# Rolling the image loop: 24 written-out steps become 6 passes of a hardware loop over 4 steps

## The chip, the cores and the metric

The kernel runs on one core of one Trainium2 chip. The metric is the time of the program on the device in microseconds, as a median of several executions. One execution was also profiled; all rows below come from it.

## What is computed

The program is a one-layer vision tower for 32 images of 256 x 256 pixels with 3 channels.

```python
h = tok(x, scharr)                       # grey image, two 3x3 Scharr filters, |.|, mean: 256 rows of 256
h = concat([cls_tok, h], axis=1)         # 257 tokens of 256 per image
h = h + attn(layernorm(h), W1, b1, W2, b2, gamma, beta)
h = h + ffn(layernorm(h), r1_w, r1_b, r2_w, w_up, w_down, a_up, a_down)
# attn: u, v, q, k = split(silu(x @ W1 + b1)); 16 heads of 16; silu(q @ k.T) / S; (av * u) normalised, @ W2 + b2
# ffn : router over statistics and x, top 2 of 32 experts with a capacity of 321 tokens, silu(gate) * up, down;
#       plus 16 small added experts, two routed experts to each
```

The change concerns only the first large stage, which computes tok, attn and the first part of the router for each image.

## The kernel before

The program has six stages that follow one another: setup; the **image stage**; a short stage for the class tokens; the routing; the slot table; and the **expert stage** with 32 experts.

In the image stage each engine (TensorE `pe`, ScalarE `act`, VectorE `dve`, GpSimd `pool`, SyncE `sp`) has a function `body(n, r)` that issues all of that engine's work for one step n, with r = n % 4 to choose buffers. A step works on five images at once, as a software pipeline written out by hand: the convolution of image a = n + 2, the projections of b = n + 1, scores and weighted sums of c = n, output projection and second norm of d = n - 1, router of e = n - 2, and the grey sum of image n + 3. `has(m)` leaves out what lies outside of the 32 images, and is true for a value that is not a Python integer.

Every order between engines is kept by semaphores that only count up. Each wait is for a number that depends on the image, for instance

```python
pe.wait_ge(qk_act, 2 * m + 2)
wait(pe, attn, 8 * m + 2 * t)
```

`bank_free(pe, n, unit)` emits the wait for whoever last read one of two PSUM banks that fourteen units of a step share in turn. The function `steps(eng, body)` calls `body` for n = -3 to NB + 1, which is 37 steps, all written out: each wait has a constant as its value, each address is a constant.

Per step TensorE runs, in this order: transposes B0, scores 0, convolution A0, class scores E, scores 1, transposes back D0 and D1, statistics G0, projection of q B1, router, weighted 0, transposes D2, scores 2, A1, D3, weighted 1, projection of k B2, scores 3, projections of u and v B3, weighted 2, B4, transposes D4, weighted 3. The line of scores is L500, of weighted L516, of plain transposes L451, of the products in three terms (`mm3`) L197 to L199. On VectorE the bias addition of B3 and B4 is L767, the turned low parts L744, the sum of the two edges L754, the product y L758.

The expert stage has a hardware loop already (`expert_steps`, L1498): experts -1 to 3 written out, then 12 passes over two experts, then the rest written out. In it the helper `wait` is L191, the low split of the weights L1694 and L1695, the last gate L1680.

Of the kernel before, what the change touches and what calls it, by code (L numbers as in the profile page):

```python
# [112 lines left out]
def build(nc, x, cls_rows, w1, b1uv, b1qk, w2, b2, gb, taps, r1w, r1s, r1b, r2w, wexp, consts, out,  # L113
          NB=32, CAP=321):
# [8 lines left out]
    with ctx:  # L123
# [273 lines left out]
        def steps(eng, body):  # L397


            for n in range(-3, NB + 2):  # L400
                body(n, n % 4)


# [29 lines left out]
        def _(pe):  # L433
# [124 lines left out]
            def body(n, r):  # L558
# [48 lines left out]
                if has(c):  # L607
                    weighted(n, r, c, 3)

            steps(pe, body)  # L610

        @block.scalar
        def _(act):
            def body(n, r):
# [102 lines left out]
                if has(c):  # L717
                    av_copy(3)

            steps(act, body)  # L720

        @block.vector
        def _(dve):
# [23 lines left out]
            def body(n, r):  # L747
# [98 lines left out]
                if has(c):  # L846
                    dve.wait_ge(av_out, 4 * c + 4)
                    mine = clsav[:, :, c] if isinstance(c, int) else clsav[:, :, bass.ds(c, 1)].rearrange("p t o -> p (t o)")
                    nc.vector.tensor_copy(mine, avs[:, :, R]).then_inc(cls_kept, 1)

            steps(dve, body)

        @block.gpsimd
# [977 lines left out]
```

## Time and profile before

| | |
|---|---|
| time, median of 3 runs | 1625.85 us (1623.82 to 1627.63) |
| the profiled execution | 1625.85 us, its span 1623.8 us |
| TensorE matmuls busy | 1372.5 us, 85% of the span |
| TensorE weight loads busy | 1070.7 us, 66% |
| VectorE busy | 1069.5 us, 66% |
| ScalarE busy | 893.4 us, 55% |
| GpSimd busy | 420.6 us, 26% |
| mean granted TensorE clock | 0.915 |

A share is an average over stages that have different limits, so it says little about one stage: the image stage lies roughly between 60 and 890 us, the experts between 1100 and 1620 us. Busy time doesn't count register, branch, semaphore and DMA-issuing instructions, although they are in the trace under the name of the engine with a q (TensorE's stand under PEldq). Instruction fetches are in the table of DMA queues with the kind "instruction".

### The profile page before, as it was taken

The page shows a single profiled execution, that of the slowest core. Times are in us where ns is not written, and L with a number is a line of the kernel's source. Part 1 is how long each engine was busy: PE and PEld are TensorE (multiplying, and loading weights), DVE is VectorE, ACT ScalarE, POOL GpSimd, SP SyncE. Part 2 cuts the span into 40 slices and gives each one's busy share as a digit, 9 for nine tenths or more (in the row PEclk, how much of TensorE's full clock was granted, in tenths as well). Part 3 has the DMA queues.
Part 4 walks back from the last instruction along what each step waited for, and adds up shares of the span by engine and source line. Part 5 has one row for each costly group of instructions (what it writes and reads, how often), then busy time and mean ns, then how long its engine had stood idle before and what let it go on. Part 6 is the DMA issues. An engine that isn't in the chain of part 4 may idle for free. (4 is left out here: it accounts for less than half of the span.)

```text
span 1623.8 us, 32944 instructions
## 1 busy us (share of the span) xinstructions
PE 1372.5 (85%) x12125; PEld 1070.7 (66%) x12125; DVE 1069.5 (66%) x2947; ACT 893.4 (55%) x1594; POOL 420.6 (26%) x370
## 2 busy tenths in 40 slices
PE   2399999999999999999995813347999999999996
PEld 1256666666666666666663713236999999999996
DVE  3246666666666666666655297785777778777773
ACT  0177677677677676776662215434545555555552
POOL 0002212212112122122111000003545555555453
PEclk9599999999999999999997555577999999999998
DMA  3433434424434334244101331004656556565552
GB/s 119 132 90 98 129 86 109 128 74 122 112 82 130 103 91 129 80 115 128 50 31 36 109 82 1 1 0 129 182 144 188 146 181 183 144 191 163 164 157 25
DMA packets 128702, 177.27 MB, mean 109 GB/s; under 512 B 19966, under 2 KB 116996, under 8 KB 124484
## 3 DMA queue, kind: packets, MB, share of 16 engines
q1 hardware_dynamic: 111172, 154.38, 31.2%
q0 software_dynamic: 17408, 21.25, 7.7%
q8 instruction: 78, 1.28, 0.3%
q14 instruction: 44, 0.36, 0.1%
HBM read 134.17 MB, written 41.41 MB: 108 GB/s over the span
## 5 line engine op out<-in xcount | busy, mean ns | idle before, releaser
L621 ACT ACTIVATE at<-ps_s 128x1024 f32<-128x1024 f32 x256 | 248.8, 1027 | 42.2 <-PE ps_s L500 42.2
L197 PE MATMUL ps_s<-xet,whi 128*128 128x322 f32 x640 | 206.8, 323 | 18.0 <-issue 11.0
L1773 POOL DMA_INDIRECT out_rows<-ye,slot_token x96 | 151.3, 1576 | 227.4 <-ACT ye L1631 217.8
L198 PE MATMUL ps_s<-xet,wlo 128*128 128x322 f32 x640 | 201.0, 314 | 0.0
L199 PE MATMUL ps_s<-xet,whi 128*128 128x322 f32 x640 | 199.6, 312 | 0.0
L1600 ACT ACTIVATE sg<-ps_s 128x322 f32<-128x322 f32 x160 | 70.6, 441 | 170.5 <-PE ps_s L199 134.5
L1695 DVE TENSOR_TENSOR wlo<-raw,whi 128x640 fp32r<-128x640 f32 x192 | 156.9, 818 | 1.3 <-ACT whi L1610 1.3
L500 PE MATMUL ps_s<-q,k 32*128 32x256 f32 x2048 | 146.6, 400 | 4.6 <-ACT at L621 1.4
L197 PEld LDWEIGHTS ps_s<-xet,whi 128*128 128x128 f32 x640 | 122.3, 191 | 26.1 <-issue 26.1
L197 PE MATMUL ps_av<-whi,hs 128*128 128x256 f32 (+1 forms) x480 | 135.2, 282 | 2.9 <-DVE wlo L1695 2.9
L516 PE MATMUL ps_av<-at,uv 128*16 128x257 f32 x2048 | 136.0, 383 | 0.3 <-ACT at L679 0.3
L199 PE MATMUL ps_av<-wlo,hs 128*128 128x256 f32 (+1 forms) x480 | 135.3, 282 | 0.0
L198 PE MATMUL ps_av<-whi,hs 128*128 128x256 f32 (+1 forms) x480 | 135.1, 281 | 0.0
L199 PEld LDWEIGHTS ps_s<-xet,whi 128*128 128x128 f32 x640 | 122.4, 191 | 0.0
L198 PEld LDWEIGHTS ps_s<-xet,wlo 128*128 128x128 f32 x640 | 122.3, 191 | 0.0
L1757 POOL DMA_INDIRECT xe<-token_rows,slot_token x96 | 112.0, 1166 | 31.7 <-issue 28.7
L500 PEld LDWEIGHTS ps_s<-q,k 32*128 32x128 f32 x2048 | 92.5, 184 | 38.5 <-ACT at L621 20.0
L1678 DVE TENSOR_TENSOR hm<-ps_s,sg 128x322 f32<-128x322 f32 x128 | 63.2, 494 | 74.7 <-ACT sg L1600 51.9
L857 POOL TENSOR_TENSOR rsz<-vez,n 128x2 f32<-128x2 f32 x32 | 31.0, 970 | 276.7 <-DVE vez L734 276.7
L1610 ACT ACTIVATE whi<-raw 128x640 fp32r<-128x640 f32 x128 | 93.5, 732 | 11.9 <-PEq L1454 11.9
L441 PE MATMUL ps_f<-halo,band 108*32 108x256 f32 x1024 | 70.8, 396 | 26.3 <-DMA halo<-gray_dram 25.3
L197 PE MATMUL ps_f<-xt,w1s 128*128 128x256 f32 x256 | 78.8, 308 | 10.6 <-DVE y L758 9.2
(355 smaller groups left out, 3365.1 us busy)
## 6 DMA issues: line engine op xcount, KB each, us to landing
raw<-in_wexp SPq DMA_DIRECT2D x32, 1280.0 KB, 6.2
halo<-gray_dram SPq DMA_DIRECT2D x96, 288.0 KB
xb<-in_x SPq DMA_DIRECT2D x64, 384.0 KB, 4.7
raw<-in_wexp SPq DMA_DIRECT2D x32, 640.0 KB
gray_dram<-g SPq DMA_DIRECT2D x32, 256.0 KB, 3.1
out_rows<-h SPq DMA_DIRECT2D x64, 128.0 KB, 6.5
token_rows<-xf SPq DMA_DIRECT2D x64, 128.0 KB, 3.7
pre_dram<-pre SPq DMA_DIRECT2D x32, 128.0 KB, 4.8
```

Source lines behind the costliest of these rows:

```text
L197: nc.tensor.matmul(o, lh, rh, start=first, stop=False)
L198: nc.tensor.matmul(o, ll, rh, start=False, stop=False)
L199: return nc.tensor.matmul(o, lh, rl, start=False, stop=last)
L441: last = nc.tensor.matmul(bank(unit)[32 * j:32 * j + 32, 256 * f:256 * f + 256], band[:, f, :], halo[r % 2][:, 4 * hf + j, :], start=True, ...
L500: last = nc.tensor.matmul(ps_s[j // 2][:, j % 2, kt, :], k2[r % 2][32 * j:32 * j + 32, e, a, kt * 128:kt * 128 + 128], q2[r % 2][32 * j:32 ...
L516: last = nc.tensor.matmul(o[32 * j:32 * j + 16, 0:R + 1], uv[r % 2][:, kt, 256 + h * 16:256 + h * 16 + 16], at[:, t, j, kt, 0:R + 1], star ...
L621: nc.scalar.activation(at[:, t, 2 * i:2 * i + 2, :, 0:R].rearrange("p j k q -> p (j k) q"), ps_s[i][:, :, :, :].rearrange("p j k q -> p (j ...
L1600: nc.scalar.activation(sg[b][:, :], ps_s[b][:, 0, :, :].rearrange("p k q -> p (k q)")[:, 0:CW], ACT.Silu).then_inc(gate_act, 1)
L1610: nc.scalar.activation(whi[r][:, lo:hi], raw[r][:, lo:hi], ACT.Copy).then_inc(w_hi_up, 1)
L1695: nc.vector.tensor_tensor(wlo[r][:, lo:hi], raw[r][:, lo:hi], whi[r][:, lo:hi].bitcast(f32), ALU.subtract).then_inc(done, 1)
L1757: nc.gpsimd.indirect_dma_start(out=xe[r][0:w, st, :], out_offset=None, in_=token_rows, in_offset=bass.IndirectOffsetOnAxis(ap=slot_token[0 ...
L1773: nc.gpsimd.indirect_dma_start(out=out, out_offset=bass.IndirectOffsetOnAxis(ap=slot_token[0:w, 3 * m + st:3 * m + st + 1], axis=0), in_=y ...
```

## The change

`steps` writes out n = -3 to 2, then runs n = 3 to 26 as six passes of a hardware loop with four steps in its body, then writes out n = 27 to 33. In the loop n is `i * 4 + (3 + k)`, a value held in a register, and r is the constant `(3 + k) % 4`. `body` and all that it calls are unchanged; waits and addresses which depend on n are now worked out on each engine's sequencer. Every engine has its own loop; no barrier stands between passes.

```diff
         def steps(eng, body):
 
 
-            for n in range(-3, NB + 2):
+            n0, per = 3, 4
+            loops = max(0, (NB - 4 - n0) // per)
+            for n in range(-3, n0):
+                body(n, n % 4)
+            if loops > 0:
+                with eng.Fori(0, loops) as i:
+                    for k in range(per):
+                        body(i * per + (n0 + k), (n0 + k) % 4)
+            for n in range(n0 + per * loops, NB + 2):
                 body(n, n % 4)
```

## Rows read from the trace of the kernel before

**Rows 1.** Table of windows: us, then busy us (instructions) of PE, PEld, DVE, ACT, POOL.

```profile
400.00:800.00 400.00, 392.46 (x4105) 252.72 (x4103) 263.64 (x907) 283.25 (x500) 77.69 (x81) 1.00 0.38 103
1205.00:1540.00 335.00, 326.75 (x2410) 321.07 (x2409) 261.29 (x562) 176.86 (x347) 178.01 (x131) 1.00 0.59 172
```

**Rows 2.** One line, 400 to 800 us, once a step: duration min/median/max, first and last start.

```profile
L691 ACT ACTIVATE pre<-ps_f x16: 384/384/384, 411.9 to 783.9; 128x256 f32<-128x256 f32 x16
```

**Rows 3.** Waits of TensorE, 400 to 800 us: total, times, longest.

```profile
PE ps_f L197 <- DVE y L758: 4.8, 16, 0.3
```

**Rows 4.** TensorE in order of time: start us, us.

```profile
504.56 1.15 PE L500 MATMUL ps_s<-q,k 32*128 32x256 f32 x16
...
524.48 1.06 PE L516 MATMUL ps_av<-at,uv 128*16 128x257 f32 x16
525.60 0.63 PE L451 MATMUL ps_f<-cst,xn 128*128 128x128 f32 x4
```

**Rows 5.** VectorE in order of time, around a step's edge.

```profile
521.57 0.69 DVE L767 TENSOR_TENSOR uvp<-ps_f,b1uv_sb 128x512 f32<-128x512 f32 x1 [0.97 <-PE ps_f L199]
...
524.11 0.68 DVE L831 TENSOR_REDUCE stats<-xf 128x2 f32<-128x512 f32 x1
...
524.77 0.68 DVE L767 TENSOR_TENSOR uvp<-ps_f,b1uv_sb 128x512 f32<-128x512 f32 x1
...
529.83 0.42 DVE L754 TENSOR_TENSOR h<-edge 128x256 f32<-128x256 f32 x1 [1.70 <-ACT edge L628]
```

**Rows 6.** The expert loop's own line, 1205 to 1540 us (a q marks an engine's sequencer).

```profile
L1498 DVEq FUSED_REGOPS  x11: 85/85/85, 1205.2 to 1514.5; - x11
...
L1498 PEldq COMPARE_BRANCH  x10: 207/208/220, 1231.6 to 1510.1; - x10
L1498 PEldq FUSED_REGOPS  x10: 59/59/59, 1231.9 to 1510.3; - x10
```

**Rows 7.** One line, 500 to 525 us: TensorE's wait behind a score group.

```profile
L524 PEldq EVENT_SEMAPHORE  x1: 51/51/51, 504.6 to 504.6; - x1
```

**Rows 8.** Two lines, whole run: register instructions of the wait helper and of split_lo.

```profile
L191 PEldq ALU_OP  x96: 32/32/36, 1173.8 to 1539.4; - x96
...
L191 PEldq FUSED_REGOPS  x48: 37/40/51, 1170.5 to 1530.8; - x48
...
L1694 DVEq FUSED_REGOPS  x48: 46/46/71, 1174.9 to 1536.3; - x48
```

**Rows 9.** One line of VectorE, experts in the loop, then written out.

```profile
L1680 DVE SCALAR_TENSOR_TENSOR hm<-ps_s,sg x21: 493/494/495, 1219.2 to 1528.6; 128x322 f32<-128x322 f32 x21
...
L1680 DVE SCALAR_TENSOR_TENSOR hm<-ps_s,sg x4: 493/494/494, 1544.0 to 1590.0; 128x322 f32<-128x322 f32 x4
```

**Rows 10.** Waits of SP, 400 to 600 us.

```profile
SPq L896 <- DVE g L796: 123.8, 8, 15.6
```

**Rows 11.** Two lines, 400 to 800 us: TensorE's own wait instructions.

```profile
L191 PEldq EVENT_SEMAPHORE  x81: 51/51/51, 401.6 to 798.4; - x81
...
L420 PEldq EVENT_SEMAPHORE  x114: 51/51/51, 401.5 to 799.0; - x114
```

**Rows 12.** DMA queues, 400 to 800 us: packets, MB, share of 16 engines.

```profile
q8 instruction: 33, 0.54, 0.6%
q14 instruction: 17, 0.14, 0.1%
```

**Rows 13.** DMA queues, 1205 to 1540 us, all that moved anything.

```profile
q1 hardware_dynamic: 6330, 43.20, 33.1%
q0 software_dynamic: 11745, 14.43, 25.6%
q14 instruction: 1, 0.01, 0.0%
```

**Rows 14.** DMA issues of the whole run: KB each, us to landing.

```profile
out_rows<-h SPq DMA_DIRECT2D x1, 32.0 KB, 1.5
...
token_rows<-meta SPq DMA_DIRECT2D x1, 0.4 KB, 6.0
```

## The prediction

> **What bounds the kernel now.** I read the stages first, in the table of windows: between 400 and 800 us, inside the image stage, matmuls cover 392.46 of 400 us at full clock, DVE 264, ACT 283, POOL 78 [rows 1]. TensorE is the bound there. One ACT instruction that occurs once per step runs 16 times from 411.9 to 783.9 us: (783.9 - 411.9) / 15 = 24.80 us per step [rows 2]. The expert stage (1205 to 1540 us) is TensorE's too, 326.75 of 335 us.
>
> Next the waits of TensorE alone. The only one listed in those 400 us is 0.3 us per step on VectorE's y [rows 3]. In the order of time there are two more short spots around a step's edge [rows 4]: the last group of a step (L516, 16 matmuls) runs 524.48 to 525.54, the next step's transposes (L451) start at 525.60, so 0.06 us idle. VectorE's rows say what they wait for: the second bias add (L767) runs 524.77 to 525.45 and frees the bank [rows 5]. It sits behind an unbroken run of VectorE work that starts at 521.57. So VectorE has no slack ahead of that point, and much slack after it: it idles 1.70 us before L754 at 529.83 [rows 5].
>
> **The change part by part.** Steps 3 to 26 (24 of 37) become 6 passes of a loop over 4 steps. No matmul, activation, vector instruction or transfer is added, removed or reordered; r takes the same values. Three things are new.
>
> *1. A loop end on each engine.* The expert stage already has such a loop, so its price is in the trace [rows 6]: on TensorE's sequencer a branch (208 ns) and a fused register instruction (59 ns), on VectorE the same register instruction takes 85 ns. Is it covered? TensorE's sequencer runs ahead of its array. L524 is a wait that stands behind the 16 matmuls of L500; it executes at 504.6 [rows 7], while those matmuls run from 504.56 to 505.71 [rows 4]. So a group of 16 is handed over almost as it starts, and the sequencer is about 1 us ahead at its end. At the step's edge that gives 525.60 - 524.6 = 1.0 us of cover for 0.3 us of loop end. VectorE meets its own loop end some 2.4 us ahead of L754; whatever it loses there up to 1.70 us goes into the idle before L754 [rows 5]. Cost 0 on both. If cover were gone: 0.3 x 5 = 1.5 us.
>
> *2. Register arithmetic for waits and addresses.* A wait for a constant becomes a wait for 4i + c, times a factor. In the expert loop TensorE executes at the wait helper alone 96 + 48 register instructions in 12 passes, 32 to 40 ns each, and VectorE 48 fused ones at L1694 alone [rows 8]. They are one for each distinct value, not one for each wait. Counting distinct values in the four bodies I get about 65 for TensorE, 56 for ACT, 41 for VectorE a pass. What did they cost the experts? L1680 runs 21 times from 1219.2 to 1528.6 in the loop: 309.4 / 20 = 15.47 us; written out, 4 times from 1544.0 to 1590.0: 46.0 / 3 = 15.33 [rows 9]. So 0.14 us per expert. That is the upper neighbour for a step of images. The lower end is nothing: in the run of VectorE work that ends at L767, the new value would be worked out while L831 (0.68 us) runs [rows 5], and TensorE's fall under its 1 us lead. Nearer to nothing, since VectorE needs some 10 new values a step against some 17 an expert: I take 0.05 us x 24 = 1.2 us (0 to 0.14 x 24 = 3.4).
> SP needs address arithmetic for 11 transfers a step. It waits 123.8 / 8 = 15.5 us a step for g [rows 10]; hidden. ACT and POOL are busy 283 and 78 of 400 us and TensorE waits for neither [rows 1, 3].
>
> *3. Instruction fetch at the loop's return.* TensorE executed 4105 + 4103 matmuls and loads [rows 1] and about 195 wait instructions in those 400 us [rows 11], and 33 instruction packets of 16 KB arrived [rows 12]: 8403 / 33 = 255 instructions per packet, so one packet of 256 for every 256 executed. In 1205 to 1540 us there is no packet of that queue at all, though 10 loop returns happened [rows 13]: a loop body of some 470 instructions (15.47 us x 2 x 4819 / 335 matmuls and loads, 445, plus waits and register instructions) is kept. Code behind the program counter is therefore retained, but no row shows how much. The new body is 400 / 24.80 = 16.1 steps for 8403, so 521 a step, 2084 for four, plus about 65: some 2150 instructions, 8.4 packets, 4.5 times the expert loop. Does it still fit? The rows bound that only from below (470 fit). I take it that it doesn't, so each of the 5 returns waits for a packet from memory. The price: a packet's time is 0.6% of 16 x 400 us = 38 us over 33, 1.16 us [rows 12]; the time around it is bounded by the smallest lone transfers, 32 KB in 1.5 us and 0.4 KB in 6.0 us behind others [rows 14]. Taking the 1.5 us row less the little that 32 KB need, 1.4 + 1.16 = about 2.5 us (up to 7.2). Less 1.0 us of lead: 1.5 us per return, 7.5 us in all (0 to 31). It isn't recovered later, as TensorE has no idle to give back. ACT, VectorE, SP share another instruction queue with 17 packets of 8 KB in 400 us; their bodies (about 250 and 300 instructions) are shorter, their misses would fall into the same pause or into VectorE's 1.70 us.
>
> One rule speaks against the change. The Trainium skill (Runtime: NRT & Kernel Launch, "Instruction fetch mechanics") says that a taken branch to a page outside the current window makes the engine stall for a DMA of that page, and that full unrolling is preferred for that reason. It puts that window at two pages; this trace shows no stall or packet at a loop of nearly that length on TensorE, and doesn't show the limit. Another page of the Trainium skill (Advanced Engine Details and Errata, "ISA Cache") gives 128 KB for TensorE, which at 16 KB per 256 instructions would be 2048; by that the body of 2150 misses on every return, by a window of more than 2150 the change would cost only the register part.
>
> Sum, against the profiled execution's 1625.85 us (its span 1623.8, and equal to the median): 0 + 1.2 + 7.5 = +8.7, so 1634.5 us. What could be saved is nearly nothing: packets that no longer come took none of TensorE's time, since the step is 24.80 us with them arriving.
>
> **The rivals.**
> A. The fetch is hidden or not needed (the window holds the body, or a miss is under 1.0 us). For: no miss anywhere in the trace. Against: the body is 4.5 times the loop that was retained. Time: +1.2, range 0 to 3.4: 1625.9 to 1629.3, about 1627.
> B. A return costs far more, because several packets have to come first, or because ACT and VectorE miss as well, one after the other. For: transfers behind others take 6.0 us [rows 14]; against: the queues are quiet at a step's edge. At 3 to 6.2 us a return: +16 to +32, 1642 to 1658.
> C. No miss, but register arithmetic stands in the unhidden run on VectorE. At the dearest register instruction of VectorE (0.085 us, [rows 6]), two of them a step make 0.17 x 24 = +4.1: 1630. The experts' 0.14 speaks for it.
> D. Faster. A wait that is now an instruction of its own (51 ns on TensorE, 12 a step [rows 11]) can be attached to a matmul once its value is in a register. Two places a step where TensorE waits just in time are in [rows 3, 4]; if those and a third were each released 51 ns sooner: 0.15 x 24 = -3.7, 1622.2 us. It decides only if three places gain and no return is missed. Against: the experts take longer in their loop than written out, not shorter [rows 9].
>
> **How the numbers follow.** A measurement here tells from no change what is over 0.2%, 3.25 us. Forecast (misses of 0.8 to 3 us after the lead, +4 to +16 us): 0.53. A 0.24, B 0.12, C 0.05, D 0.06. Slower by over 0.2%: forecast, B and C, 0.70; within: A, 0.24; faster: 0.06. The range runs from 1625.5, which takes in all of A, to 1650, which takes in the forecast's whole span and half of B; outside are D and the rest of B, about 0.12. The forecast's own range is 1630 to 1642.
>
> **What the changed kernel's profile would show.** Steps of 24.80 to 24.90 us within a pass, and every fourth from the loop's start longer by about 1.5 us, five times; there TensorE idle before L451 (by its new line) for "issue" or its sequencer, and an instruction packet of 16 KB landing in that idle. Right for A: equal steps. Still about 33 TensorE packets per 400 us if the body doesn't fit, none after the first pass if it does. Right for step 2: register instructions near 16 a step on TensorE, and the y wait still 0.3 us. I am wrong if packets stop coming inside the loop, if they keep coming but returns show no idle, or if the steps inside a pass all grow by more than 0.14 us.

## The result, and the profile after: 1.7% slower, at both of the places that were priced

| | before | after |
|---|---|---|
| time, median of 4 runs on the same chip | 1625.21 us (1623.82 to 1627.63) | 1652.75 us (1651.79 to 1653.08) |
| ratio | 1 | 1.0167, 95% interval 1.0151 to 1.0181 |
| span of the profiled execution | 1623.8 us | 1652.6 us |

The kernel became 27.5 us slower. The forecast was 1634.5 us, its range ended at 1650. The direction was right, the size was not: three times the forecast loss.

In the changed kernel `steps` has its loop at L405, and every line of the image stage behind it is 8 higher (L500 is L508, L451 is L459, L516 is L524, L526 is L534, L767 is L775, L691 is L699). First the step's length. This is the line that occurs once a step, over nearly the whole image stage, before and then after:

```profile
L691 ACT ACTIVATE pre<-ps_f x24: 384/384/384, 188.7 to 759.1; 128x256 f32<-128x256 f32 x24
```
```profile
L699 ACT ACTIVATE pre<-ps_f x22: 385/386/389, 189.8 to 737.2; 128x256 f32<-128x256 f32 x22
```

Before: (759.1 - 188.7) / 23 = 24.80 us. After: 547.4 / 21 = 26.07 us. The starts of L699 one by one split this. Steps inside a pass last 25.19 to 25.27 us, about 25.22 in the mean, so +0.42 on each of 24 steps, 10 us. The five steps with a return of the loop last 28.36, 29.35, 27.84, 28.95 and 29.24 us, which over 25.21 is 3.15, 4.14, 2.63, 3.74 and 4.03, 17.7 us together. 10 + 17.7 = 27.7, and 27.5 were measured. So there are two losses, and both need a cause.

The waits of TensorE give both their place. Changed kernel, 180 to 800 us: what waited for what, us in total, times, longest (waits under 0.15 us are left out of such rows):

```profile
PE ps_f L459 <- issue: 14.4, 5, 3.1
PE ps_f L197 <- DVE y L766: 7.1, 24, 0.3
PE ps_f L534 <- issue: 5.0, 20, 0.3
PE ps_f L459 <- DVE uvp L775: 1.1, 7, 0.2
PE ps_s L508 <- ACT at L629: 0.6, 2, 0.3
```

Before, only the y row was there, with the same 0.3 us a step [rows 3]. New are five idle spots of nearly 3 us before a step's first transposes (L459), and one of 0.25 us a step before L534, the first matmul of "transposes back D0"; the last two rows come to 1.7 us together. "issue" means that nothing in the trace was awaited: the engine's own sequencer was late.

**The returns.** The loop's own line in the changed kernel (a q marks a sequencer; duration minimum/median/maximum in ns):

```profile
L405 PEldq COMPARE_BRANCH  x6: 82/3457/3799, 253.7 to 775.8; - x6
L405 POOLq COMPARE_BRANCH  x6: 40/45/53, 254.2 to 776.3; - x6
...
L405 ACTq COMPARE_BRANCH  x6: 40/45/45, 254.8 to 776.9; - x6
...
L405 DVEq COMPARE_BRANCH  x6: 50/56/69, 255.8 to 777.9; - x6
```

TensorE's branch took 208 ns in the expert loop [rows 6]. Here five taken ones take 3.80, 3.74, 3.33, 3.31 and 3.59 us, the last, not taken, 82 ns. The other four engines' branches stay at 40 to 69 ns. The DMA queues of 400 to 800 us, and of 566 to 571 us around one return:

```profile
q8 instruction: 37, 0.61, 0.6%
```
```profile
q8 instruction: 2, 0.03, 2.4%
```

TensorE's packets still come, 37 in 400 us where there were 33: ten for each pass of 2135 instructions, so more than one for every 256. q14, which had 17 packets before [rows 12], has no row now, so the other engines' bodies are kept. The return itself, TensorE in order of time (start, us; in brackets the idle time and what ended it), and below it an ordinary step's edge:

```profile
566.13 1.06 PE L524 MATMUL ps_av<-at,uv 128*16 128x257 f32 x16
569.84 0.65 PE L459 MATMUL ps_f<-cst,xn 128*128 128x128 f32 x4 [2.64 <-issue]
570.42 2.09 PE L508 MATMUL ps_s<-q,k 32*128 32x256 f32 x16
...
596.29 0.63 PE L459 MATMUL ps_f<-cst,xn 128*128 128x128 f32 x4
596.85 1.15 PE L508 MATMUL ps_s<-q,k 32*128 32x256 f32 x16
```

Two things show. The pause is 2.64 us (3.14, 3.07, 2.66, 2.64, 2.92 over the five returns, sum 14.4). And the same 16 matmuls of L508 take 2.09 us behind the pause against 1.15. The table of windows says why (us, busy us of PE, PEld, DVE, ACT, POOL, then the granted clock), for the first 4 us behind each return:

```profile
257.80:262.00 4.20, 3.91 (x52) 2.36 (x56) 0.69 (x1) 2.90 (x5) 0.00 (x0) 1.00 0.01 4
361.70:366.00 4.30, 4.25 (x40) 2.47 (x44) 0.69 (x1) 1.96 (x3) 0.00 (x0) 0.60 0.01 4
466.30:470.00 3.70, 3.59 (x48) 2.05 (x48) 0.69 (x1) 2.35 (x3) 0.00 (x0) 1.00 0.02 4
569.80:574.00 4.20, 4.16 (x36) 2.42 (x40) 0.69 (x1) 1.93 (x3) 0.00 (x0) 0.59 0.02 4
674.70:679.00 4.30, 4.24 (x44) 2.31 (x46) 0.69 (x1) 2.86 (x4) 0.00 (x0) 0.68 0.01 4
```

Three of the five pauses were followed by 3.4 us at half clock (1.2 instead of 2.4 GHz). These are the three dear ones: a step's excess less its pause is 0.0, 1.1, 0.0, 1.1 and 1.1 us over the five returns, so the clock adds 1.1 us where it falls.

The packets' own times split the branch. In each of the five exactly one 16 KB packet lies inside it: it starts 0.94 to 1.39 us after the branch began, takes 0.88 to 1.39 us, and the branch ends 1.33 to 1.50 us after it. The next packet starts only after the branch.

**The steps inside a pass.** D0's first matmul waits for ScalarE's class scores `cls_s`. Before, then after:

```profile
505.14 0.38 ACT L675 ACTIVATE cls_s<-ps_f 64x256 fp32r<-64x256 f32 x1
...
505.64 0.50 PE L526 MATMUL ps_f<-vc,cls_s 64*128 64x512 f32 x1
```
```profile
600.63 0.39 ACT L683 ACTIVATE cls_s<-ps_f 64x256 fp32r<-64x256 f32 x1
...
601.45 0.49 PE L534 MATMUL ps_f<-vc,cls_s 64*128 64x512 f32 x1 [0.24 <-issue]
```

ScalarE is done at 505.52, TensorE starts 0.12 us later; in the changed kernel ScalarE is done at 601.02, TensorE starts 0.43 us later. These are the 0.31 us. What TensorE's sequencer does in them (start in us, ns, operation, line, semaphores waited for; the listing of all its instructions, not a view of the page):

```
601.050   36 ALU_OP           L191  waits S[128]   <- cls_act, the late one
601.152   36 ALU_OP           L531  waits S[133]
601.248   51 EVENT_SEMAPHORE  L532  waits S[129]
601.354   37 FUSED_REGOPS     L428  waits S[133]
601.441  183 LDWEIGHTS        L534  waits S[112]
```

The wait for cls_act is the first in program order. With constants it was attached to the weight load itself (S[128] at 505.638), and the other waits had been done in two instructions of their own at 504.64 and 505.04, while L500 ran. With values in registers, three of the five waits listed are carried by a register instruction that works out a later wait's value, and one by an instruction of its own. So the late wait stands first, and four sequencer instructions, 0.1 us apart, start only once it has come true. The same happens on VectorE ahead of B3's bias: a register instruction carries the wait for `uv_ps`, and the bias starts 0.085 us after it (592.179 and 592.264); that bias starts the unbroken run of VectorE work which ends in the second bias (L775 at 595.46), and the second bias frees the bank for L459, whose idle grew from 0.06 to about 0.15 us. The two places make 0.31 + 0.08 = 0.39 of the 0.42 us.

### The profile page after: what moved, and what is told of

Read it like the earlier page. It is cut to its first block and busy times, and to the rows that moved or that the text cites. A ratio compares the mean times of both kernels' runs of the same rounds, so it can differ in the third digit from the quotient of the medians.

```text
span 1652.6 us, 34121 instructions
## 1 busy us (share of the span) xinstructions
PE 1379.8 (83%) x12125; PEld 1073.6 (65%) x12125; DVE 1071.2 (65%) x2947; ACT 893.9 (54%) x1594; POOL 423.9 (26%) x370
## 5 line engine op out<-in xcount | busy, mean ns | idle before, releaser
L508 PE MATMUL ps_s<-q,k 32*128 32x256 f32 x2048 | 148.6, 404 | 4.6 <-ACT at L629 2.0
L524 PE MATMUL ps_av<-at,uv 128*16 128x257 f32 x2048 | 136.0, 383 | 0.3 <-ACT at L687 0.3
L508 PEld LDWEIGHTS ps_s<-q,k 32*128 32x128 f32 x2048 | 93.5, 186 | 38.8 <-ACT at L629 19.4
```

Source lines behind the costliest of these rows:

```text
L508: last = nc.tensor.matmul(ps_s[j // 2][:, j % 2, kt, :], k2[r % 2][32 * j:32 * j + 32, e, a, kt * 128:kt * 128 + 128], q2[r % 2][32 * j:32 ...
L524: last = nc.tensor.matmul(o[32 * j:32 * j + 16, 0:R + 1], uv[r % 2][:, kt, 256 + h * 16:256 + h * 16 + 16], at[:, t, j, kt, 0:R + 1], star ...
```

## The experiments

Two theories. **Mine**: the returns are TensorE's fetch alone (its body has 2135 instructions, more than it keeps) and the rest is the order of waits on TensorE and, less, VectorE. **Rival**: both losses are the loops' as such, through the work of every engine's sequencer or through all engines missing together. Each run has the kernel before beside it on the same chip (medians 1624.8 to 1625.3 us).

### Passes of two steps on TensorE alone

```diff
-        def steps(eng, body):
+        def steps(eng, body, per=4):
...
+            loops = max(0, (NB - 4 - n0) // 4) * 4 // per
...
-            steps(pe, body)
+            steps(pe, body, 2)
```

> TensorE alone loops over 2 steps (12 passes, a body of about 1080 instructions), the other engines over 4 as in the changed kernel. Theory (the 3.3 to 3.8 us at each of five returns is a refetch because 2150 instructions are not kept): the eleven returns of TensorE cost nothing, no instruction packet of 16 KB comes between the first passes and the loop's end, steps of 25.2 us throughout, 1652.75 - 17.7 = 1635 us. Rival (a return of this loop costs about 3.5 us whatever its length): eleven of them, 1652.75 + 6 x 3.5 = 1674 us.

1633.41 us (1632.67 to 1635.53), ratio 1.0047 (1.0032 to 1.0063). TensorE's body now has 1071 instructions. Its branches (11 returns), its packets from 180 to 780 us (49 in the kernel before), its waits and the once-a-step line:

```profile
L405 PEldq COMPARE_BRANCH  x12: 76/208/242, 202.3 to 756.5; - x12
```
```profile
q8 instruction: 4, 0.07, 0.0%
```
```profile
PE ps_f L197 <- DVE y L766: 7.2, 24, 0.3
PE ps_f L534 <- issue: 5.6, 23, 0.3
PE ps_f L459 <- DVE uvp L775: 0.6, 4, 0.2
```
```profile
L699 ACT ACTIVATE pre<-ps_f x23: 385/385/386, 188.8 to 743.0; 128x256 f32<-128x256 f32 x23
```

More than twice the returns, and all 3 us pauses are gone, with 19.3 of the 27.5 us (17.7 were expected). Only TensorE's loop was changed, so the rival of all engines missing together is out as well. The step is 554.2 / 22 = 25.19 us, the same as inside a pass before: the second loss has nothing to do with the returns.

### The class scores' wait behind the other waits

The kernel of the last experiment, and in it:

```diff
                 bank_free(pe, n, u)
+                if c is not None and has(c):
+                    pe.wait_ge(cls_act, c + 1)
                 nc.tensor.matmul(bank(u)[:, :], cls_s[...
...
                     score(n, r, c, 1)
-                    pe.wait_ge(cls_act, c + 1)
                     wait(pe, av_out, 4 * c)
```

> As the run with TensorE's pass of 2, and TensorE's wait for the class activation (true last) is written behind the four waits that stood behind it, directly ahead of the matmul. Theory (four sequencer instructions in a row stand behind the release of that wait): the 0.31 us at D0 goes to under 0.1, 24 x 0.25 to 0.31 = 6 to 7.5 us less than that run, 1628 to 1629 us. Rival (register waits cost at each wait alike, about 16 a step): no more than 1 us less.

1626.3 us (1624.89 to 1630.82), ratio 1.0006 (0.9997 to 1.0015). Waits of TensorE and the once-a-step line:

```profile
PE ps_f L197 <- DVE y L769: 7.2, 24, 0.3
PE ps_f L459 <- DVE uvp L778: 1.4, 9, 0.2
```
```profile
L702 ACT ACTIVATE pre<-ps_f x23: 385/385/387, 188.9 to 736.4; 128x256 f32<-128x256 f32 x23
```

The row of L534 is gone, the step is 547.5 / 22 = 24.89 us, 0.30 shorter. One wait moved gives back 1633.4 - 1626.3 = 7.1 us. The loop with passes of two steps now equals the kernel written out, within 0.15%.

### VectorE's late wait last as well

```diff
                 def biased(hf):
-                    dve.wait_ge(uv_ps, 2 * b + hf + 1)
                     wait(dve, uv_act, 2 * b + hf - 1)
+                    dve.wait_ge(uv_ps, 2 * b + hf + 1)
```

> As the run with the class wait last, and VectorE's two waits ahead of the bias additions are exchanged, so that the projection's comes last. Theory: the 0.08 us at B0 goes as well, 2 us less than that run, 1626 to 1627 us, the same as before the change within 0.2%. Rival: unchanged against that run.

1626.59 us (1625.16 to 1628.9), ratio 1.0003 (0.9994 to 1.0012). The row of L459 is gone from TensorE's waits and L702 gives 546.5 / 22 = 24.84 us a step, 0.045 less. On 24 steps that would be 1.1 us, which the time doesn't show; 2 us had been expected. This part of the theory is seen in the trace only, at about half of its size.

### The same order, written out

The edit of the class scores' wait in the kernel before, without a loop.

> The kernel before, all written out, with the class wait written last on TensorE. Theory: the place of that wait matters only where register instructions stand between it and the matmul; here nothing changes, steps of 24.80 us, within 0.1% of before. Rival (the order helps by itself, and the 7 us gained in the loop were that): 3 to 7 us faster than before.

1626.78 us (1624.15 to 1627.26), ratio 1.0008 (0.9994 to 1.0022), step 24.80 us. With constants the order of these waits is worth nothing that shows in the step or beyond the interval. Only register values make it matter.

### The returns alone

The changed kernel, passes of four on every engine, with that edit.

> The changed kernel (all engines in passes of 4) with TensorE's class wait written last, as in the run that took it from 1633 to 1626 us. Theory: the two prices add, so 7.5 us less than the changed kernel, 1645 us, steps of 24.9 us and five returns of 2.6 to 3.1 us idle on TensorE, some of them with its clock at half for a stretch behind. Rival (with more slack in the steps the other engines make up for part of a return): under 1642 us.

1647.43 us (1644.21 to 1650.59), ratio 1.0138 (1.0123 to 1.0153). Waits of TensorE, 180 to 780 us:

```profile
PE ps_f L459 <- issue: 14.1, 5, 3.2
PE ps_f L197 <- DVE y L769: 7.2, 24, 0.3
```

The returns' 14.1 us are as before the edit, the row of L534 is gone. The two losses add up in the trace. Its steps inside a pass last 24.9 us, its five steps with a return 30.25, 28.76, 28.03, 27.52 and 27.70 us, which over 24.9 is 17.8 together; in the changed kernel it was 17.7. The profiled executions took 1654.37 and 1647.07 us, 7.3 apart, where 7.5 was expected. The medians are only 5.3 apart, with an interval of 2.4 us on either side of each. The clock fell to half behind two of these five pauses, for 6.8 us from the end of one of 2.81 us on and for 3.4 us behind one of 2.69 us; the longest, 3.18 us, kept full clock.

### Only TensorE written out, only TensorE looped

```diff
-            steps(pe, body)
+            steps(pe, body, False)
```

> The changed kernel with TensorE's steps written out and the other four engines looped over 4 steps. Theory: only VectorE's 0.085 us ahead of the bias addition is left, steps of 24.88 us, 24 x 0.08 = 2 us over the kernel before, 1627 us, no pause at the returns. Rival (the other engines' returns or address work cost TensorE too): over 1630 us.

1627.54 us (1625.58 to 1629.31), ratio 1.0015 (1.0006 to 1.0024). All other engines loop and return with nothing to see; the step is 24.93 us. The reverse, TensorE in passes of two and the other four written out:

```diff
-        def steps(eng, body):
+        def steps(eng, body, per=0):
...
+            loops = max(0, (NB - 4 - n0) // 4) * 4 // per if per else 0
...
-            steps(pe, body)
+            steps(pe, body, 2)
```

> Only TensorE loops, over 2 steps; the other four engines are written out. Theory: the 0.31 us at D0 of each looped step alone, steps of 25.1 us, 24 x 0.31 = 7.5 us over the kernel before, about 1633 us, and no longer pause ahead of B0 than the 0.06 us of before. With the run in which TensorE was written out (+2.6) that makes the whole of the changed kernel's register part. Rival (the 0.31 us needs the other engines' delays): under +4 us.

1633.85 us (1631.69 to 1635.75), ratio 1.0054 (1.0037 to 1.0071). L534's idle is there in full (5.7 us, 23 times), L459's is not listed, the step is 25.09 us. So of the +0.42 us about 0.3 is TensorE's own and about 0.1 the others', and the rival, every sequencer's work, is excluded as the main part: four looping engines cost 1627.54 - 1624.91 = 2.6 us of time. Of their 0.13 us a step, 0.09 is L459's idle; the rest isn't located.

### Passes of twelve steps

```diff
-            n0, per = 3, 4
+            n0, per = 3, 12
```

> The changed kernel with two passes of 12 steps for six of 4: one return in place of five, the register work of 24 steps as before. Theory: 24 x 0.42 + 3.5 = 13.6 us over the kernel before, 1639 us. A body of about 890 instructions on VectorE may now be too long as well; if its refetch and ACT's are not hidden behind TensorE's, 1 to 4 us more. Rival (price goes with the steps in the loop, not the returns): 1652 us as the changed kernel.

1637.98 us (1635.78 to 1639.47), ratio 1.0086 (1.007 to 1.0101). One return instead of five:

```profile
PE ps_f L534 <- issue: 5.7, 23, 0.3
PE ps_f L459 <- issue: 3.1, 1, 3.1
```

The branch took 3735 ns, that step 28.3 us, all others 25.2. A body three times as long costs the same once: the price is per return, not per length. q14 packets came again here (21 from 400 to 700 us), so at least one of the other bodies (690 instructions on ScalarE, 852 on VectorE) was no longer kept either, and no idle of TensorE is listed for them.

### Where TensorE's limit lies: the expert loop made longer

The kernel before, with its image stage written out, and the expert loop over 8 (three passes), 12 (two passes) and 6 (four passes) instead of 2:

```diff
-            with eng.Fori(0, (NE - 8) // 2) as i:
-                for k in range(2):
-                    body(i * 2 + (4 + k), k)
+            with eng.Fori(0, (NE - 8) // 8) as i:
+                for k in range(8):
+                    body(i * 8 + (4 + k), k % 2)
```

> The kernel before (images written out), with the experts' loop as 3 passes over 8 experts where there were 12 over 2. TensorE's body is then about 8 x 237 = 1900 instructions, 7.4 packets. Theory (some 2048 instructions are kept): the two returns show TensorE's usual idle, the time stays within 0.2% of 1625 us. Rival (the limit lies between 1080 and 1900, for instance because packets fetched ahead take room): a refetch at both returns, TensorE's branch 3.3 to 3.8 us where it was 0.21, the part above its lead added twice, +4 to +6 us.

> The kernel before, with the experts' loop as 2 passes over 12 experts: a body of about 2850 instructions on TensorE. Theory: at the single return the branch takes 3.3 to 3.8 us, as in the image loop, and an instruction packet lands in it; some 1 to 3 us more in all, as the experts' lead of up to 2.9 us covers a part. Rival (the stall belongs to the image stage's position, not to the body's length): the branch takes 0.21 us and nothing changes.

> The kernel before with the experts' loop as 4 passes over 6 experts: about 1420 instructions on TensorE, between the 1071 that were kept and the 1887 that were not. If it is kept: branches of 0.21 us, no packets of 16 KB between the first pass and the loop's end, within 0.2% of before. If not: three returns of 3.3 to 3.6 us, of which 1.2 us idle ahead of the next matmul is left, and the DMA queue brings a packet for every 256 instructions.

| experts a pass | instructions a pass on TensorE | taken branch | time | ratio (95%) |
|---|---|---|---|---|
| 6 | 1416 | 213 to 241 ns | 1626.12 us | 1.0011 (1.0001 to 1.002) |
| 8 | 1887 | 3353 and 3560 ns | 1632.67 us | 1.0053 (1.0038 to 1.0069) |
| 12 | 2828 | 3408 ns | 1635.63 us | 1.0065 (1.0049 to 1.008) |

The loop's line and the packets from 1260 to 1555 us, passes of eight (the kernel before has one packet of each queue there):

```profile
L1498 PEldq COMPARE_BRANCH  x3: 83/3353/3560, 1290.3 to 1544.9; - x3
```
```profile
q8 instruction: 20, 0.33, 0.5%
...
q14 instruction: 14, 0.11, 0.1%
```

TensorE's waits from 1200 to 1540 us in passes of eight show the idle time, two spots at the returns and two at the next expert, 1 to 1.4 us each. They are put down to VectorE's hm; in the kernel before neither row is there:

```profile
PE ps_s L197 <- DVE hm L1680: 2.6, 2, 1.4
PE ps_s L197 <- DVE hm L1678: 2.3, 2, 1.3
```

These are 4.9 of the 7.8 us. The rest isn't located. q14's packets show that another engine's body (275 instructions on ScalarE, 372 on VectorE) wasn't kept either, and no run separates what that cost; TensorE's own limit is read from its branch and its packets.

Passes of six have no row of q8 in that stretch, and

```profile
L1498 PEldq COMPARE_BRANCH  x4: 76/216/241, 1261.3 to 1540.3; - x4
```

My theory that a body under 2048 instructions is kept fell with passes of eight; passes of six return like a short loop. TensorE's limit lies between 1416 and 1887 instructions. Passes of twelve took 10.7 us, far more than one return explains. TensorE's idle rows from 1200 to 1540 us sum to 13.5 us there against 8.7 before, part of it waiting for xe's gather, and many experts lasted 15.5 to 16.5 us instead of 15.46; q14 brought 17 packets in that stretch. Why is open.

### A loop of a single pass

```diff
-            n0, per = 3, 4
+            n0, per = 3, 24
```

> All engines run steps 3 to 26 as one pass of a 24-step loop: all register waits, no return. Theory: only the 0.42 us a step remain, 24 x 0.42 = 10 us, 1635 us, steps of 25.2 us, two spots longer than in the kernel before: 0.31 us at the transposes back D0 and 0.08 us at B0. Rival (a return also spoils later steps of its pass, so part of the 0.42 us is the loop's): steps of 24.8 to 25.0 us, below 1631 us.

1625.88 us (1622.87 to 1628.23), ratio 1.0001 (0.9991 to 1.001). Apart from the loop's own start and end (one ALU_OP and one branch on each engine) the trace has no register instruction in the image stage: with one pass n became a constant. I had expected 1635 us and steps of 25.2 us, so the run doesn't separate what it was made for. It shows only that 24 steps behind a loop's entry, with constants, last 24.80 us.

## Why the prediction missed, point by point

**What bounds the stage** held. TensorE sets every step, and nothing lost on it was given back.

**Step 1, the loop end, at 0** held in substance. Passes of two on TensorE return 11 times at about 208 ns and show no pause; so 0.2 us is covered.

**Step 2, register arithmetic, at 0.05 us a step (0 to 0.14) with TensorE's part under its lead: this step failed.** It measured 0.42 us, 10 us instead of 1.2. The count was right (294 single and 78 fused register instructions in 24 steps on TensorE, 15.5 a step; the prediction said near 16). The cover was not. I counted the 1.0 us lead of [rows 4, 7] as if it held everywhere. But a lead ends at each wait that comes true late: behind it the sequencer has none, and all that stands there is in the open. I had looked for such a place in VectorE's run [rows 5], where there is one (B3's bias, 0.08 us), and given it a chance of 0.05 (rival C); I missed the larger one on TensorE, since D0 showed no idle before: the order of its waits cost nothing then. What the experts' loop lost, 0.14 us [rows 9], was no upper bound for another body, because it depends on how many instructions stand behind a late wait, not on their number in all. Moving one wait gave back 7 of the 10 us.

**Step 3, a fetch at five returns, right in kind, too small in size.** TensorE's 2135 instructions (I said 2150) are not kept, it misses at each return, the others don't, and each return waits for one packet: as said. Packets come somewhat more often than once in 256, ten for a pass of 2135. The price was off three times. The branch takes 3.3 to 3.8 us, not 2.5: the packet has the size taken (0.88 to 1.39 us against 1.16), but the time around it, put at 1.4 us from a transfer of data [rows 14], is 2.4 to 2.8. Only 0.67 us is hidden, not 1.0: at 566.255 the branch starts, 0.94 us before L524's end, and from the branch's end at 569.563 to the first matmul at 569.84 another 0.28 us pass; 0.94 - 0.28 = 0.66, and the five returns each give 0.66 or 0.67 (3.80 - 3.14, 3.59 - 2.92). And half clock behind three of the pauses, which I had not thought of, adds 1.1 us to each. 3.54 us a return instead of 1.5: 17.7 against 7.5.

The Trainium skill (Runtime: NRT & Kernel Launch, "Instruction fetch mechanics") says a taken branch out of the window stalls until the page is there. The trace agrees, with 3.3 to 3.8 us and one packet inside each branch. The window of two pages that the Trainium skill names in the same place doesn't hold for TensorE: 1416 instructions, 5.5 pages of 256, return in 0.2 us without a packet. From the 128 KB that the Trainium skill states for TensorE (Advanced Engine Details and Errata, "ISA Cache"), the prediction estimated 2048 instructions. A body of 1887 was fetched anew, so what is usable in a loop is less; the measurement decides.

**The rivals.** A (no miss, 0.24) is excluded. B (3 to 6.2 us a return) has the size of the returns, at its lower edge, but none of its reasons: one packet and not several is waited for, and no second engine misses. Its band of 1642 to 1658 holds the result, at 0.12, and that is luck in part: the returns alone would make 1643, and the rest is register work that B put at 1.2 us. C had the right kind of place on the wrong engine: register instructions in the open, 4.1 us on VectorE, where TensorE's cost 7 and the other four engines' loops together 2.6. D gave nothing: the y wait stayed 0.3 us, and no step became shorter. The range ended at 1650 because it cut off half of B and because each case let only one of the two costs be large; here both were. The sign that I had named for an error, steps inside a pass that grow by more than 0.14 us, appeared.

## What to carry to other kernels

Before a loop replaces written-out code, count TensorE's instructions in the body against a loop that is known to be kept; here 1416 returned in 0.2 us, and from 1887 on each return cost a pause of 1.2 to 3.2 us, so passes of two steps instead of four saved 19 us. Then look, for each engine that sets the time, at what stands behind the wait that comes true last: with register values put that wait last in program order, directly ahead of the instruction that needs it. None of the looped versions beat the kernel written out; with both cares taken the loop is merely free.

## What the runs showed of the hardware

- TensorE keeps a loop body of 1416 instructions and fetches one of 1887 anew. A taken branch on it costs 207 to 252 ns in the first case and 3.3 to 3.85 us in the second, whatever the body's length (1887, 2135, 2828 or 6391). One 16 KB packet lies in each of these 14 long branches, 0.92 to 1.39 us after its start, and the branch ends 1.3 to 1.5 us after the packet. In the image loop ScalarE's taken branches take 45 ns, VectorE's 56 to 69.
- Bodies of 234 instructions on ScalarE and 292 on VectorE were kept (no packet of q14 from 400 to 800 us in the changed kernel).
- Pauses of 2.6 to 3.2 us on TensorE were followed by half clock in five cases of eleven (three of five in the changed kernel, two of five with the class wait last, the one with passes of twelve not), four times for 3.4 us and once for 6.8. It was no matter of the pause's length alone: 3.14 and 3.18 us kept full clock, 2.64 didn't.
- Register instructions take 36 or 37 ns on TensorE ahead of D0 but follow one another at about 0.1 us, and each of the three there carries a wait. With constants the late wait was attached to the weight load instead.
- A hardware loop of a single pass left no register arithmetic but the loop's own.
